# Other units for six tiles and a piece's top, other places in the last batch, and an ending with five additions on VectorE

**Profiler page.** How to read it: one execution, slowest core, us unless ns; L and a number is a source line. 1 busy time by engine, 2 the same in 40 slices (tenths; PEclk the granted TensorE clock), 3 DMA queues, 4 the chain that set the end, 5 groups by cost and what they waited for, 6 DMA issues and landing times.

```text
span 774.2 us, 21599 instructions; the slowest of 8 cores (767.8 to 774.2 us)
## 1 busy us (share of the span) xinstructions
PE 734.0 (95%) x8455; PEld 473.3 (61%) x8455; DVE 524.2 (68%) x1253; ACT 471.4 (61%) x963; POOL 374.8 (48%) x387
## 2 busy tenths in 40 slices
PE   8999999989999999999989999999989999999992
PEld 3454565555555556555655655565555599999991
DVE  5887767669887886886678878666654328433445
ACT  3737767647766776786677778866665653222223
POOL 6145646528756774976397568633332434000003
PEclk9999999999999999999999999999999999999997
DMA  8535445675786569477857657436973420400002
GB/s 269 195 76 150 124 108 133 161 196 138 193 220 177 162 175 269 137 202 196 225 131 226 168 171 201 137 93 174 271 202 88 131 90 16 138 2 3 3 2 109
DMA packets 73700, 113.44 MB, mean 147 GB/s; under 512 B 25472, under 2 KB 36736, under 8 KB 71808
## 3 DMA queue, kind: packets, MB, share of 16 engines
q1 hardware_dynamic: 66112, 103.80, 47.8%
q10 hardware_dynamic: 7488, 8.27, 4.2%
HBM read 68.98 MB, written 14.72 MB: 108 GB/s over the span
## 4 chain that ended last, share of the span: by engine, by line
PE 75%; ACT 5%; DVE 4%; issue 4%; POOL 4%; DMA 4%; SPq 2%; POOLq 1%; ACTq 1%; DVEq 0%
PE ps L892 56%; PE ps L1071 6%; PE ps L1051 4%; PE ps L1022 3%; DMA moments<-moments_dram 2%; PE ps L903 2%; PE ps L1016 2%; POOL pt L1489 2%; SPq L752 1%; DMA piece<-in_w_ff 1%; PE ps L921 1%; POOL xt L1477 1%; PE ps L1053 1%; ACT v L1202 1%; ACT p L1285 1%
## 5 line engine op out<-in xcount | busy, mean ns | idle before, releaser
L1489 POOL TENSOR_TENSOR pt<-p,pt 128x512 f16<-128x512 f32 (+7 forms) x256 | 202.8, 799 | 210.3 <-ACT p L1285 209.7
L892 PE MATMUL ps<-xn,w_in 128*128 128x512 f16 (+1 forms) x1152 | 210.4, 328 | 1.0 <-DVE xn L1571 0.5
L892 PE MATMUL ps<-w_in,xn 128*128 128x512 f16 x768 | 186.8, 382 | 0.0
L1282 ACT ACTIVATE pt<-ps,exp_scale 128x512 f16<-128x512 f32 (+7 forms) x256 | 128.2, 501 | 37.7 <-PE ps L1053 32.9
L892 PEld LDWEIGHTS ps<-xn,w_in 128*128 128x128 f16 x1152 | 89.2, 98 | 77.4 <-issue 16.1
L1285 ACT ACTIVATE p<-ps,exp_scale 128x512 f32<-128x512 f32 (+7 forms) x256 | 129.4, 506 | 1.4 <-POOL pt L1489 1.4
L1071 PEld LDWEIGHTS ps<-v,pt 128*128 128x128 f16 x2048 | 94.0, 98 | 46.9 <-issue 6.6
L892 PEld LDWEIGHTS ps<-w_in,xn 128*128 128x128 f16 x768 | 73.1, 98 | 75.6 <-issue 3.8
L1673 DVE CUSTOM_DVE_ANT_0 unmaxed<-ps,mask_q,mx_from 128x512 bf16<-128x512 f32 x128 | 93.4, 748 | 31.7 <-PE ps L1022 29.9
L1071 PE MATMUL ps<-v,pt 128*128 128x65 f16 x2048 | 105.2, 194 | 2.5 <-ACT o_raw L1311 1.9
L1262 ACT ACTIVATE v<-ps 128x512 f16<-128x512 f32 x64 | 39.3, 615 | 71.7 <-issue 45.9
(11 more groups left out here) (166 smaller groups left out, 989.8 us busy)
## 6 DMA issues: line engine op xcount, KB each, us to landing
ks<-kstage SPq DMA_DIRECT2D x264, 64.0 KB, 2.5
piece<-in_w_ff SPq DMA_DIRECT2D x64, 256.0 KB, 4.7
xs<-in_x_nat SPq DMA_DIRECT2D x20, 512.0 KB, 6.2
xt<-in_x_t SPq DMA_DIRECT2D x20, 512.0 KB, 6.5
ff_dram<-piece_parts SPq DMA_DIRECT2D x32, 256.0 KB, 4.5
ks<-kstage ACTq DMA_DIRECT2D x120, 64.0 KB, 2.8
moments<-moments_dram SPq DMA_DIRECT2D x5, 1024.0 KB, 7.7
xn<-ff_dram SPq DMA_DIRECT2D x4, 1024.0 KB, 7.6
```

The lines of the kernel that those rows point to most:

```text
L892: last = nc.tensor.matmul(out, lhs(x, e), rhs(y, e), start=start and e == 0 and k == 0, stop=stop and e == EC - 1 and k == len(PASSES) - 1 ...
L1282: nc.scalar.activation(pt_v[:, u, 0, :, u * OWN:NQ], bank, ACT.Exp, scale=exp_scale[:, 0:1])
L1489: nc.gpsimd.tensor_tensor(pt_v[:, u, 1, :, u * OWN:NQ], p32[:, count % 2, :, 0:NQ - u * OWN], pt_v[:, u, 0, :, u * OWN:NQ], ALU.subtract). ...
```

**Timings so far.**

- time, median of 3 runs (lowest to highest): 777.15 us (774.44 to 777.61)
- time of the profiled execution: 776.16 us
- its span, slowest core; all cores: 774.2 us; 767.8 to 774.2 us
- granted TensorE clock, mean of each core: 0.983 to 0.987
- busy: TensorE, VectorE, ScalarE, GpSimd: 734.0, 524.2, 471.4, 374.8 us
- share of the span: 95%, 68%, 61%, 48%
- the longest chain of waits, by engine: TensorE 75%, ScalarE 5%, VectorE 4%, GpSimd 4%, DMA 4%

**Task.**

```python
def attn(query, key, value, w_in, w_out):      # key and value are not given: query serves
    qkv = einsum('bte,fe->btf', query, in_proj_weight)   # causal softmax(q k / sqrt(32)) v
    return einsum('bte,fe->btf', softmax(scores) @ v, out_proj_weight)

def ffn(x, wf, uf, bf, wi, ui, bi, wc, uc, bc, wo, uo, bo, in_c):
    def step(c, xt):
        ft = sigmoid(xt @ wf.T + c @ uf.T + bf)
        it = sigmoid(xt @ wi.T + c @ ui.T + bi)
        gt = tanh(xt @ wc.T + c @ uc.T + bc)
        return ft * c + it * gt, None
    c_final, _ = lax.scan(step, c0, x)          # 8 steps, 1,024 rows each
    return tanh(x @ wo.T + c_final @ uo.T + bo)

x = x + attn(layernorm(x), ...)
x = x + ffn(layernorm(x), ...)
```

**Patch.** Three sets of constants are altered, and the body of the recurrence's update. One of three extra places for a piece's top, unit (4, 2), is given up and unit (10, 2) is taken. Tiles 8 to 11 are normalised a unit earlier, 13 and 15 later; tiles 13 to 15 are turned later; within a unit the normalisation of a tile now comes ahead of the turn of another. In the last batch five output products and two first gates stand in other units, and in the tail of the last batch one step comes a place later. The state is kept doubled (`twice_c`), so that the update of a chunk takes five instructions where it took six. The residual addition of batch 4 goes from GpSimd to VectorE, which then has five.

```diff
@@ -61,7 +61,7 @@
 
 
 TOPS_AT, TOPS_SKIP, SPLITS_AT, SCALE_LATER = (1, 4, 7), ((1, 1), (2, 1), (3, 1), (7, 1), (11, 1)), (5, 7), 5
-TOPS_TOO = ((4, 2), (5, 2), (9, 2))
+TOPS_TOO = ((5, 2), (9, 2), (10, 2))
 ROUNDS = ((0, 1), (1, 2), (2, 3), (3, 5))
 MADE_BUSY, MADE_SELECT, MADE_FIRST, MADE_SHIFTS, MADE_ONES, MADE_ZEROS, MADE_ALL = 9, 11, 12, (13, 14, 16), 15, 17, 18
 
@@ -92,22 +92,22 @@
 THIRD_LOADS_AT, THIRD_STATS_AT, THIRD_MOMENTS_AT = (1, 5, 9, 13), (6, 8, 14, 16), (9, 17)
 
 RING = 4
-TILES_AT = {3: 2, 4: 4, 5: 6, 6: 8, 7: 10, 8: 14, 9: 15, 10: 17, 11: 18, 12: 22, 13: 23, 14: 25, 15: 26}
-TURNS_AT = {1: 1, 2: 4, 3: 6, 4: 8, 5: 10, 6: 12, 7: 14, 8: 16, 9: 17, 10: 19, 11: 22, 12: 24, 13: 25, 14: 27, 15: 30}
+TILES_AT = {3: 2, 4: 4, 5: 6, 6: 8, 7: 10, 8: 13, 9: 14, 10: 16, 11: 17, 12: 22, 13: 24, 14: 25, 15: 30}
+TURNS_AT = {1: 1, 2: 4, 3: 6, 4: 8, 5: 10, 6: 12, 7: 14, 8: 16, 9: 17, 10: 19, 11: 22, 12: 24, 13: 27, 14: 28, 15: 32}
 SECOND_QUERIES_AT, SECOND_QUERIES_LOW_AT, SECOND_STACK_AT = 15, 16, (16, 20)
 
 ENDING = {(7, 0): (("load_ff", 0),), (6, 0): (("load_ff", 1),), (6, 5): (("load_ff", 2),), (5, 2): (("load_ff", 3),),
           (4, 0): (("load_ff", 4),), (4, 2): tuple(("load_x2", b) for b in range(B - 2)),
-          (4, 5): (("output_x", 0), ("output_x_copy", 0)), (4, 7): (("output_x", 1), ("output_x_copy", 1)),
-          (3, 5): (("output_x", 2), ("output_x_copy", 2)), (3, 6): (("load_ff", 5),),
+          (4, 6): (("output_x", 0), ("output_x_copy", 0)), (3, 2): (("output_x", 1), ("output_x_copy", 1)),
+          (3, 6): (("load_ff", 5), ("output_x", 2), ("output_x_copy", 2)),
           (3, 7): (("output_x", 3), ("output_x_copy", 3)), (2, 1): (("output_x", 4), ("output_x_copy", 4)),
           (2, 3): (("output_x", 5), ("output_x_copy", 5)), (2, 4): (("load_x2", B - 2), ("load_ff", 6)),
-          (1, 0): (("output_x", 6), ("output_x_copy", 6), ("load_ff", 7)), (1, 1): (("gate_x", 0, 0),),
-          (1, 2): (("state_start",),), (1, 3): (("gate_x", 0, 1),), (1, 5): (("state_gates",),)}
-
-RESIDUAL_BY_GPSIMD, RESIDUAL_LATER = (0, 1, 2, 4), 5
-
-LAST_TAIL_AT = {0: (3, 0, 0, 0, 1, 0, 0, 1, 2), 1: (1, 0, 1, 1, 0, 1, 0, 1, 1)}
+          (2, 7): (("gate_x", 0, 0),), (1, 0): (("load_ff", 7),), (1, 1): (("output_x", 6), ("output_x_copy", 6)),
+          (1, 2): (("state_start",), ("gate_x", 0, 1)), (1, 5): (("state_gates",),)}
+
+RESIDUAL_BY_GPSIMD, RESIDUAL_LATER = (0, 1, 2), 5
+
+LAST_TAIL_AT = {0: (3, 0, 0, 0, 1, 0, 0, 1, 2), 1: (1, 0, 1, 1, 0, 1, 0, 0, 2)}
 
 
 def unit_index(n, u):
@@ -161,12 +161,12 @@
         add("tile_copy", t)
 
     def tiles(unit):
+        for t, at in TILES_AT.items():
+            if at == unit:
+                make_tile(t)
         for t, at in TURNS_AT.items():
             if at == unit:
                 turn_tile(t)
-        for t, at in TILES_AT.items():
-            if at == unit:
-                make_tile(t)
 
     def first_split(first, last):
 
@@ -507,6 +507,7 @@
         rstd2 = sb("rstd2", [P, 1], F32)
         top, all_top, floor, scale, inv = (sb(name, [P, 5], F32) for name in
                                            ("top", "all_top", "floor", "w_scale", "w_inv"))
+        half_scale = sb("half_scale", [P, 1], F32)
         exp_scale, y_scale = sb("exp_scale", [P, 1], F32), sb("y_scale", [P, 1], F32)
         piece_tops = sb("piece_tops", [P, 2, FF // 2, EC], F32)
         ff_top, ff_all, ff_floor = (sb(name, [P, 1], F32) for name in ("ff_top", "ff_all", "ff_floor"))
@@ -560,8 +561,8 @@
         x1_all = pt[:, 0:2 * B * E].bitcast(F32).rearrange("p (b e) -> p b e", b=B)
         c_parts = kstage[:, :].rearrange("p (s l e q) -> p s l e q", s=2, l=HL, e=EC)
         gates = xs[:, 0:2 * GATES * NQ].rearrange("p (s g q) -> p s g q", s=2, g=GATES)
-        fc, ig, total = (xs[:, (2 * GATES + i) * NQ:(2 * GATES + i + 1) * NQ] for i in range(3))
-        c = xs[:, (2 * GATES + 3) * NQ:(2 * GATES + 3 + EC) * NQ].rearrange("p (e q) -> p e q", e=EC)
+        fc, ig = (xs[:, (2 * GATES + i) * NQ:(2 * GATES + i + 1) * NQ] for i in range(2))
+        twice_c = xs[:, (2 * GATES + 3) * NQ:(2 * GATES + 3 + EC) * NQ].rearrange("p (e q) -> p e q", e=EC)
         bo_row = piece[:, 0:E]
 
         ps = ctx.enter_context(nc.psum_tensor("ps", [P, 8, E], F32))
@@ -1611,6 +1612,7 @@
 
                     power_of_two(inv[:, 4:5], all_top[:, 4:5], 1.0)
                     after(nc.vector.reciprocal(scale[:, 4:5], inv[:, 4:5]))
+                    after(nc.vector.tensor_scalar(half_scale[:, :], scale[:, 4:5], 0.5, None, ALU.mult))
                 nc.vector.reciprocal(scale[:, some], inv[:, some]).then_inc(w_scaled, 1)
                 dve.wait_ge(w_scaled, r + 1)
                 if r == 1:
@@ -1763,8 +1765,8 @@
                                                piece_parts[:, i % 2, 0], ALU.mult, ALU.subtract).then_inc(piece_done, 1)
 
             def state_parts(m, slot):
-                after(nc.vector.tensor_scalar(c_parts[:, slot, 0, m], c[:, m], scale[:, 4:5], None, ALU.mult))
-                nc.vector.scalar_tensor_tensor(c_parts[:, slot, 1, m], c[:, m], scale[:, 4:5], c_parts[:, slot, 0, m],
+                after(nc.vector.tensor_scalar(c_parts[:, slot, 0, m], twice_c[:, m], half_scale[:, :], None, ALU.mult))
+                nc.vector.scalar_tensor_tensor(c_parts[:, slot, 1, m], twice_c[:, m], half_scale[:, :], c_parts[:, slot, 0, m],
                                                ALU.mult, ALU.subtract).then_inc(c_done, 1)
 
             def state_start():
@@ -1789,11 +1791,10 @@
                 count = t * EC + m
                 dve.wait_ge(gates_done, count + 1)
                 forget, take_in, cell = (gates[:, count % 2, g] for g in range(GATES))
-                before = c[:, m] if t else c_start[:, m:m + 1].broadcast_to([P, NQ])
+                before = twice_c[:, m] if t else c_start[:, m:m + 1].broadcast_to([P, NQ])
                 after(nc.vector.scalar_tensor_tensor(fc, forget, 1.0, before, ALU.add, ALU.mult))
                 after(nc.vector.scalar_tensor_tensor(ig, take_in, 1.0, cell, ALU.add, ALU.mult))
-                after(nc.vector.tensor_tensor(total, fc, ig, ALU.add))
-                after(nc.vector.tensor_scalar(c[:, m], total, 0.5, None, ALU.mult))
+                after(nc.vector.scalar_tensor_tensor(twice_c[:, m], fc, 0.5 if t else 1.0, ig, ALU.mult, ALU.add))
                 state_parts(m, (t + 1) % 2)
 
             def output(b):
```

**After the run.** Run time went down by 1.1%.

The changed kernel took 767.73 us (median of 4 runs, 765.11 to 769.38) beside 776.28 us before: ratio 0.9885, 95% interval 0.9849 to 0.9920, that is 8.9 us or 1.15% faster. A second measurement gave 0.9881 (0.9842 to 0.9920).

A forecast was written before the change was run, and what follows sets the result against it. TensorE, busy for 95% of the span, was taken as the bound. Terms 3.5 + 1 + 0.26 + 2.0 = 6.8 us, taken as 6.2 for waits given back: 777.15 - 6.2 = 770.9 us, range 768.0 to 775.0.

The forecast's parts named there:

- The stop of 3.5 us: TensorE's wait at 155 us, behind VectorE's 5.12 us wait for a piece in unit (4, 2); moving that top gives -3.5 us.
- The top's new place: Unit (10, 2), where piece loads took 2.6 to 5.4 us; nearly no wait was expected.
- strongest way to the other side: Unit (10, 2)'s top meets 512 KB loads and stops VectorE; moved tiles and output products open waits of some 4 us: 778 us.
- The tiles: Six tiles in other units, normalisation ahead of the waiting copy: -1 us, from ScalarE's 1.6 us wait near 127 us and small ones.
- The last batch: Moved output products and first gates change no TensorE work; its waits there are about 1 us each: 0.
- The ending: After GpSimd's fourth addition, at the end: with five additions on VectorE the last store issue ends near 769.3 us, -2.0 us.
- The shorter cell update: In the recurrence, one instruction less, showing only in the last step: 0.26 us off.

**Why it came out faster, and by more than predicted.**

The change made the kernel 1.15% faster (ratio 0.9885, 0.9849 to 0.9920; 776.28 to 767.73 us). The prediction was 770.9 us with a range down to 768.0, so the direction was right and the size fell short, just outside the range. The main cause of the outcome is the schedule of the tiles: their order within a unit and the new units of seven of them, without anything else of the change, gave a ratio of 0.9942, 4.2 us in time and 5.2 us in the mean span of the cores; the order alone gave 0.9976. Next come the new places in the last batch (0.9953 alone, 3.5 us) and the ending (2.2 us by the two traces). The moved top gave nothing alone (1.0005) and costs 2.9 us in the whole change.

Three steps of the prediction failed. It booked 3.5 us for moving the top, which gave 0 alone and costs 2.9 us in the whole. It gave the tiles 1 us, which brought 5.2. It set the last batch to nothing, which brought 3.5. That 770.9 us came so near is in part luck: the top was overrated by 6.4 us and the other two were underrated by 7.7 us together. Only the ending was right in mechanism and size.

- **The stop of 3.5 us.** The prediction said that it goes because the piece's top in front of it is moved. It went, but the moved top was not needed for it. With the tiles' part alone and the top in its old place VectorE waited 0.33 us for the piece instead of 5.12, and the exponentials of unit (5, 0) started 5.2 us earlier, as with the whole change. The piece can be loaded only when the top two pieces earlier has freed the buffer. VectorE copied tile 15 ahead of that freeing top; with the tile turned later, the copy and a wait in front of it (0.69 + 1.28 us) stand behind it. So the distance from the freeing top to the one that needs the piece went from 3.8 to 5.7 or 5.8 us on every core, and the transfer, 6.5 to 8.7 us with the old units, was mostly there within 5.2 us. That the distance grew by just this copy is read from the rows; tile 15 was not moved alone, and why the transfer is shorter was not tried. With only the order altered, the wait was still 3.40 to 5.55 us over the cores.

- **Its size.** The prediction took TensorE's wait of 3.5 us alone; the gain at this place was 5.2 us against the profile of before. There the wait is 2.7 to 3.7 us over the eight cores, 3.2 in the mean, and behind it the granted clock of every core fell to half, the lower of the two levels, for 3.4 us (on one core for 6.8 us), which by the rows costs 1.9 us of work at full clock in the mean: 3.2 + 1.9 = 5.1. In another profile with this stop unchanged the same stretch was 0.7 us shorter, so some 4.5 us is the more usual price. Windows of the kernel before, 154 to 168 us, with the busy time of the engines, the granted clock, the DMA share and GB/s:

```profile
154.00:159.00 5.00, 1.51 (x19) 0.82 (x18) 3.18 (x9) 0.09 (x1) 0.67 (x1) 1.00 0.83 235
159.00:163.00 4.00, 4.00 (x23) 1.91 (x23) 3.90 (x12) 1.85 (x5) 0.55 (x1) 0.57 0.71 191
163.00:168.00 5.00, 5.00 (x79) 4.13 (x78) 2.01 (x4) 2.06 (x5) 0.84 (x2) 1.00 0.91 263
```

  TensorE is busy for all 4 us of the middle window and does 23 matmuls in it. Six products of 128x512 that began at 159.11 took 2.61 us, where the like six at 153.26, ahead of the stop, took 1.46. The Trainium skill, page "TensorE: Matmul & The Clock Gate", section "What's actually happening", says that the gate sets the clock by how busy the array has been, with 1.2 GHz after an idle stretch; the trace agrees, 3.5 us idle and then 0.57 as the mean over these 4 us.

- **The top's new place.** The prediction expected nearly no wait there, as piece transfers took 2.6 to 5.4 us. The transfer did keep to that (4.3 us on the core shown); what was left out is the time until it is issued. SyncE's queue had six other transfers and a load of 512 KB in front, and the piece went out 3.2 us after its buffer was free. VectorE waited 1.1 us for the piece on that core, 0.8 to 2.9 us over the cores, and TensorE 2.6 us behind it; that stretch became 2.7 us longer. In two further profiles with the moved top the loss was 3.0 and 3.2 us; with the top put back into the changed kernel it was 0.0, and the mean span fell from 759.5 to 756.6 us. The prediction's strongest way to the other side named this mechanism; that part of it came true, and was outweighed.

- **The tiles.** Given 1 us, out of a wait of 1.6 us on ScalarE and small ones; measured 4.2 us in time (5.2 in the mean of the cores). The order gives about 2 us by taking away waits of 0.9 and 0.8 us in groups 0 and 1; it leaves the wait of 1.6 us. The new units give the rest, the stop just told (5.2 us, some 4.5 in the more usual case) less what they lose ahead of it: with the tiles' part alone the stretch up to unit (3, 4) is 2.8 us shorter, where the wait on ScalarE falls from 1.6 to 0.3 us, and the next is 4.6 us longer, with a new wait of 1.7 to 2.7 us for VectorE.

- **The last batch.** Given 0 because the waits there are about 1 us each. There were six of them with 3.9 us in all from 600 to 690 us on core 6; with the new places alone 1.1 us were left, and the kernel's mean span was 3.5 us shorter. The step that failed was to set a sum of small waits to nothing.

- **The ending.** For the stretch behind the last product 2.0 us were forecast and 2.2 measured (13.5 to 11.3 us on the mean of 8 cores). The mechanism was as said: the stores go out in order, and the fourth GpSimd addition held back the last four. It took 3.63 us beside VectorE's additions; the three that ran beside VectorE instructions with one input in PSUM took 3.73 us together. The shorter cell update, forecast at 0.26 us, shows in TensorE's wait ahead of the last product, which went from 1.18 to 0.99 us. The Trainium skill, page "GPSIMD Engine Reference", section "Specifications", states that GpSimd shares its SBUF interfaces with VectorE, with contention when a VectorE instruction reads two SBUF inputs; the trace agrees, the slow addition ran against such additions.

- **What stays open.** The shorter cell update and the five additions were not run alone; their 2.2 us rest on two traces. The parts measured alone give 5.2 (tiles) + 3.5 (last batch) + 2.2 (ending) - 2.9 (top in company) = 8.0 us, and the mean span fell by 9.2 (768.65 to 759.5); 1.2 us are not placed. Part of them lies between the last unit's exponentials and the last product: 128.5 and 128.0 us in the two profiles of the changed kernel, against 129.0 with the last batch alone, of which the shorter update explains 0.2. 1.8 us of the difference between the two first profiles was a granted clock of 0.81 in that of before alone and is no part of these numbers.

**What to carry to other kernels.**

A wait for a transfer is a matter of two ends: what frees the buffer and what needs it. Before moving the instruction that waits, look at what delays the one that frees the buffer; here the tiles' schedule did all the work, and the additional move only brought a new wait elsewhere. A transfer's time counts from its issue, so look too at what stands ahead of it in the issuing queue (3.2 us here). When an in-order engine has several small waits of the engine that bounds the kernel behind it, add them up over the stage instead of rounding each to nothing, and add the clock's fall to a stop such as the one of 3.5 us here (1.7 us or more). Undo each part of a change in the whole of it as well as trying it alone: the part that looked like the cause cost 2.9 us.

**What the runs showed of the hardware.**

After the stop of 2.7 to 3.7 us on TensorE all 8 cores of the kernel before fell to half clock for at least 3.4 us. With the last batch alone, where the stop comes from the same schedule and took 1.9 to 3.5 us, six of eight did; the two that did not had stopped for 2.1 and 2.5 us, but the one that stopped for 1.9 us did. After the wait at 135 us in the kernel with the tiles' part the four cores that had waited 1.8 to 2.7 us did and the four with 1.7 us did not; after waits of 1.0 to 2.6 us at 269 us in the changed kernel one of eight did. So one and the same schedule has cores that pay 1.7 us more than others for each such stretch, and the slowest core sets the time: in the changed kernel's profile the spans go from 755.8 us (no stretch at half clock ahead of the last product) to 767.3 us (three, which is 5.1 of the 11.5 us). The profile of before alone had a granted clock of 0.81 for 4 to 15 us between 43 and 82 us, worth 1.8 us on the mean of the cores by unit (2, 4).
